# First values in pieces, the head of attention layer 1 inside layer 0, and key columns as sums of products on VectorE

### Which function is being tuned?

```python
h = jnp.maximum(_layernorm(x, axis=-1), 0.0)
x = x + _L0_gnn_ref(h, adj)           # (adj + mask / norm(mask)) @ h / row sum
h = jnp.maximum(_layernorm(x, axis=-1), 0.0)
x = x + _L1_gnn_ref(h, adj, adj, W_sa, a_sa, W_gcnb, b_gcnb, Wa, ba, Wb, bb)
...
# _L1_gnn_ref(x, adj_a, adj_b, ...)
attn_a = jax.nn.sigmoid(jnp.concatenate([type_sum_a, x], axis=1) @ Wa.T + ba)
attn_b = jax.nn.sigmoid(jnp.concatenate([type_sum_b, x], axis=1) @ Wb.T + bb)
h = x @ W_sa
s_left = h @ a_sa[0, :Hd]
s_right = h @ a_sa[0, Hd:]
scores = s_left[:, None] + s_right[None, :]
e = jnp.where(adj_a != 0, jnp.exp(-jax.nn.leaky_relu(scores, 0.01)), 0.0)
```

### What does the change do?

The preparation is cut in four pieces of 8, 5, 7 and 6 blocks (`QUARTERS`); normalising moves from VectorE to ScalarE for the first three of them, and TensorE waits for the piece that a chunk needs, not for all. The first adjacency row is loaded ahead of x, and stores and loads of the loop change their order. The normalised features of a finished block are made and turned a chunk later than before. `right(0)` to `right(2)` and `left(0)`, `left(1)` move into blocks 17 to 22 of layer 0, in unused columns of the banks of the sums. From block 9 on `right` is gone: VectorE makes the three columns of each block by `tensor_tensor_reduce` of the block's features with three rows (`own_columns`, two blocks behind). The row for `s_right` is made once on TensorE, and those for the gates are a new input. `right(4)` to `right(8)` in layer 1 are gone too. The diff, cut to its core:

```diff
+RIGHT_COPIED_AT = {18: 0, 19: 1, 21: 2}
+QUARTERS = [(0, 8), (8, 13), (13, 20), (20, 26)]
...
+FROM_BLOCK = 9
+def columns_done(block):
+    if block >= FROM_BLOCK:
+        return block - FROM_BLOCK + 1 + sum(at <= min(block + 2, NB - 1) - (block + 2 < NB) for at in RIGHT_COPIED_AT)
+    at = next(at for at, g in RIGHT_COPIED_AT.items() if g == block // 3)
+    return at - 2 - FROM_BLOCK + 1 + sum(other <= at for other in RIGHT_COPIED_AT)
+RIGHT_END = NB - FROM_BLOCK + len(RIGHT_COPIED_AT) + 1
...
+        h_later = sb("h_later", [P, NP])
+        scratch = sb("scratch", [P, D])[:]
+        sides = sb("sides", [P, 3, D])
+        norm_shift = sb("norm_shift", [P, NB])
+        h_0 = [tile[:].rearrange("p (b d) -> p b d", d=D) for tile in (s_right, h_later)]
+        a_left, a_right = side[0][:], side[1][:]
...
-            return ps[:, (2, 3, 7, 6)[g] if g < 4 else 7, 0:4 * GB[g]].rearrange("p (b c) -> p b c", c=4)
+            at = MAXW + 16 * (g // 2)
+            return ps[:, g % 2, at:at + 4 * GB[g]].rearrange("p (b c) -> p b c", c=4)
...
+                    if not final:
+                        load_adj_2(half + 1, k, 0)
+                    if b >= 2:
+                        store(half - 1, k)
+                    if b == 14:
                         stored_until(PIECES[2])
                         load_ht_piece(0)
                         load_ht_piece(1)
+                    sp.dma_start(base[k][:], at(base_from, b)).then_inc(s["base_in"][k], 16)
+                    if not final:
+                        load_adj_2(half + 1, k, 1)
+                    if final and k == 1 and n == 0:
...
+                if value < NCH:
+                    last_block = min(NB, (c + 1) * (CW // P)) - 1
+                    pe.wait_ge(s["prep_lo"], next(b1 for b0, b1 in QUARTERS if last_block < b1))
...
-            pe.wait_ge(s["prep_lo"], NB + s["block0"])
...
+            SIDES_AT = {17: [(right, 0)], 18: [(right, 1)], 19: [(left, 0)], 20: [(right, 2)],
+                        22: [(left, 1)]}
+            def layer0(half, k):
+                b = 2 * half + k
+                if b == 3:
+                    both_weights()
+                if b == 17:
+                    pe.wait_ge(first["wts_set"], 2)
+                if b == 7:
+                    pe.wait_ge(first["wts_set"], 1)
+                    pe.wait_ge(first["m_out"], 1)
+                    for i in range(DC):
+                        mm = pe.matmul(ps[:, 0, i * P:(i + 1) * P], scratch[:, i * P:(i + 1) * P], ident[:], start=True,
+                                       stop=True)
+                    mm.then_inc(first["m_mm"], 1)
+                wait_past(pe, s["sums_read"], b - 1 + s["block0"])
+                for c in range(NCH):
+                    if after := chunk_after(half, k, c, by=AHEAD):
+                        turn_row(s, *after, ring=3)
+                    multiply(s, sum_ps[k], values, stream(half, k, c, ring=3), c)
+                    if c == 4 and b in SIDES_AT:
+                        for side_of, g in SIDES_AT[b]:
+                            side_of(g)
+                    if c == 6 and b > 0:
+                        turn_h(s, *previous(half, k))
+            for c in range(AHEAD):
+                turn_row(s, 0, 0, c, ring=3)
+            blocks(pe, layer0)
+            last = GROUPS - 1
...
-            for g in range(4):
-                right(g)
-                if g < 2:
-                    left(g)
-            pe.wait_ge(first["right_out"], 4)
...
-                if g == 0 and 1 <= step < GROUPS - 4 + 1:
-                    right(step + 3)
...
+            def first_features(i):
+                b0, b1 = QUARTERS[i]
                 act.wait_ge(s["prep_h"], i + 1)
-                act.activation(values[:, of_i, 0, :], h_0[i], ACT.Relu).then_inc(s["prep_hi"], HALF_NB)
+                for b in range(b0, b1):
+                    tile = h_0[b // HALF_NB][:, b % HALF_NB, :]
+                    last = act.activation(tile, tile, ACT.Relu, bias=norm_shift[:, b:b + 1], scale=norm[:, b, 3:4])
+                last.then_inc(s["prep_hi"], 1)
+            def first_values(i):
+                b0, b1 = QUARTERS[i]
+                if i < 3:
+                    act.wait_ge(s["prep_hi"], 2 * i + 1)
+                else:
+                    act.wait_ge(s["prep_h"], 4)
+                act.activation(values[:, b0:b1, 0, :], first_h(i), ACT.Relu).then_inc(s["prep_hi"], 1)
...
+                    if b > 0 and c == 5:
+                        normalised_0(s, *previous(half, k))
+                    if b > 1 and c == 0:
+                        ht_copy(s, half - 1, k)
+            for i in range(2):
+                first_features(i)
+                first_values(i)
             for c in range(AHEAD):
                 hi_part(s, stream(0, 0, c, ring=3), c)
+            first_features(2)
+            first_values(2)
+            first_values(3)
...
+            ht_copy(phases[0], *previous(*end))
+            act.wait_ge(phases[0]["turned"], NCH * NB)
+            act.wait_ge(phases[0]["multiplied"], NCH * NB)
+            left_copy(0)
+            normalised_0(phases[0], *end)
+            left_copy(1)
+            ht_copy(phases[0], *end)
+            adj_hi_part(0)
+            value_hi_1(0)
...
+            prep_link = chained(s["prep_chain"], 0)
+            def first_moments(i):
+                b0, b1 = QUARTERS[i]
+                dve.wait_ge(s["x_in"][b0 // HALF_NB], 16)
+                for b in range(b0, b1):
+                    last = dve.bn_stats(norm_parts[:, b, :], h_0[b // HALF_NB][:, b % HALF_NB, :])
+                prep_link(last)
+                for b in range(b0, b1):
                     last = dve.bn_aggr(norm[:, b, 0:2], norm_parts[:, b, :])
...
+                prep_link(last)
+                dve.tensor_scalar(norm[:, b0:b1, 2], norm[:, b0:b1, 1], LN_EPS, None, ALU.add)\
+                   .then_inc(s["prep_var"], 1)
+            def first_shift(i):
+                b0, b1 = QUARTERS[i]
                 dve.wait_ge(s["prep_rstd"], i + 1)
...
+                dve.scalar_tensor_tensor(out=norm_shift[:, b0:b1], in0=norm[:, b0:b1, 0], scalar=-1.0,
+                                         in1=norm[:, b0:b1, 3], op0=ALU.mult, op1=ALU.mult).then_inc(s["prep_h"], 1)
+            def last_features():
+                dve.wait_ge(s["prep_rstd"], 4)
+                for b in range(*QUARTERS[3]):
+                    tile = h_0[1][:, b - HALF_NB, :]
+                    last = dve.tensor_scalar(tile, tile, norm[:, b, 0:1], norm[:, b, 3:4], ALU.subtract, ALU.mult)
                 last.then_inc(s["prep_h"], 1)
...
+            def first_values_lo(i):
+                b0, b1 = QUARTERS[i]
+                dve.wait_ge(s["prep_hi"], 2 * (i + 1) if i < 3 else 7)
+                dve.scalar_tensor_tensor(out=values[:, b0:b1, 1, :], in0=first_h(i), scalar=0.0,
+                                         in1=values[:, b0:b1, 0, :].bitcast(F32), op0=ALU.max, op1=ALU.subtract)\
+                   .then_inc(s["prep_lo"], b1 - b0)
+            def set_weights():
+                dve.wait_ge(first["wts_in"], 10 * 16)
+                link = chained(first["chain"], 0)
+                for i in range(DC):
+                    link(dve.tensor_tensor_reduce(scratch, sa_cols[:, i, 0:D], a_right, 1.0, 0.0, ALU.mult,
+                                                  ALU.add, sa_cols[:, i, D:D + 1]))
+                    link(dve.tensor_tensor_reduce(scratch, sa_cols[:, i, 0:D], a_left, 1.0, 0.0, ALU.mult,
+                                                  ALU.add, st(0, 20 + i)))
+                    dve.tensor_copy(mix_cols[:, i, D:D + 2], gate_cols[:, :, i])
+                    dve.tensor_copy(sa_cols[:, i, D + 1:D + 3], gate_cols[:, :, 2 + i])
+                link(dve.tensor_scalar(left_cols[:, 0, :], ones[:], st(0, 20), None, ALU.mult))
+                dve.tensor_scalar(left_cols[:, 1, :], ones[:], st(0, 21), None, ALU.mult)
+                for i in range(DC):
+                    last = dve.tensor_scalar(scratch[:, i * P:(i + 1) * P], ones[:], sa_cols[:, i, D:D + 1], None, ALU.mult)
+                last.then_inc(first["wts_set"], 1)
+            def key_row():
+                dve.wait_ge(first["m_mm"], 2)
+                dve.tensor_copy(sides[:, 0], ps[:, 0, 0:D]).then_inc(first["wts_set"], 1)
+            def own_columns(half, k):
+                b = 2 * half + k
+                dve.wait_ge(s["h_done"], b + 1)
+                for junk, row_of, column in ((scratch, 0, right_col[:, b:b + 1]), (a_left, 1, gate_h[:, 0, b:b + 1]),
+                                             (a_right, 2, gate_h[:, 1, b:b + 1])):
+                    last = dve.tensor_tensor_reduce(junk, new_h[k][:], sides[:, row_of], 1.0, 0.0, ALU.mult, ALU.add,
+                                                    column)
+                last.then_inc(first["right_out"], 1)
...
+                    if b == 8 and c == 1:
+                        key_row()
```

(140 more changed lines are left out.)

10 lines of the change are left out of this document (removed).

### What does the profiler show before the change?

How to read it: one execution, slowest core, us unless ns; L and a number is a source line. 1 busy time by engine, 2 the same in 40 slices (tenths; PEclk the granted TensorE clock), 3 DMA queues, 4 the chain that set the end, 5 groups by cost and what they waited for, 6 DMA issues and landing times. The chain is left out here.

```text
span 2717.8 us, 44264 instructions
## 1 busy us (share of the span) xinstructions
PE 2583.7 (95%) x15604; PEld 2491.8 (92%) x15604; DVE 1913.2 (70%) x3513; ACT 1536.6 (57%) x2760; POOL 2020.4 (74%) x1315
## 2 busy tenths in 40 slices
PE   3999998999999999999999999999999899999997
PEld 3888888999999978999999889999999889999997
DVE  7677775777777767777776756666667566666676
ACT  4677765666666543444444565555556655555554
POOL 4666655788878746887778968777778777777787
PEclk9999998999999999999999999999999999999999
DMA  5444435233333335233333332333334623333333
GB/s 175 142 165 165 158 131 180 96 105 105 116 112 119 124 112 182 94 111 111 108 129 100 111 131 97 105 105 105 105 103 135 197 78 107 111 115 105 103 106 109
DMA packets 198221, 330.77 MB, mean 122 GB/s; under 512 B 14448, under 2 KB 137840, under 8 KB 194672
## 3 DMA queue, kind: packets, MB, share of 16 engines
q1 hardware_dynamic: 194096, 324.01, 36.8%
q10 hardware_dynamic: 3904, 3.93, 0.4%
HBM read 286.47 MB, written 41.42 MB: 121 GB/s over the span
## 5 line engine op out<-in xcount | busy, mean ns | idle before, releaser
L2262 POOL TENSOR_TENSOR wts_lo<-ring,wts_hi 128x768 fp32r<-128x768 f32 (+1 forms) x351 | 632.1, 1801 | 281.8 <-ACT wts_hi L1523 281.0
L2270 POOL TENSOR_TENSOR ring<-ring,top_m 128x768 f32<-128x768 f32 (+1 forms) x321 | 586.6, 1828 | 50.0 <-ACT top_m L1510 50.0
L1110 PE MATMUL ps<-wts_hi,values 128*128 128x384 f32 (+1 forms) x1404 | 487.8, 347 | 25.9 <-POOL wts_lo L2262 22.8
L1523 ACT ACTIVATE wts_hi<-ring 128x768 fp32r<-128x768 f32 (+1 forms) x351 | 288.0, 821 | 384.1 <-PE ps L1114 372.9
L1071 PE MATMUL ps<-q_hi,keys 128*128 128x384 f32 (+1 forms) x1404 | 478.7, 341 | 10.6 <-DVE ring L1995 4.3
L1112 PE MATMUL ps<-wts_lo,values 128*128 128x384 f32 (+1 forms) x1404 | 468.1, 333 | 0.0
L1114 PE MATMUL ps<-wts_hi,values 128*128 128x384 f32 (+1 forms) x1404 | 467.8, 333 | 0.0
L1072 PE MATMUL ps<-q_lo,keys 128*128 128x384 f32 (+1 forms) x1404 | 467.2, 333 | 0.0
L1073 PE MATMUL ps<-q_hi,keys 128*128 128x384 f32 (+1 forms) x1404 | 466.9, 333 | 0.0
L2020 DVE TENSOR_TENSOR ps<-ps,ring 128x384 f32<-128x384 f32 (+1 forms) x648 | 354.9, 548 | 57.8 <-ACT ring L1485 23.6
L1485 ACT ACTIVATE ring<-ps 128x384 f32<-128x384 f32 (+1 forms) x450 | 214.9, 479 | 190.9 <-PE ps L1073 190.7
(11 more groups left out here) (192 smaller groups left out, 5775.7 us busy)
## 6 DMA issues: line engine op xcount, KB each, us to landing
adj_ring<-in_adj_t SPq DMA_DIRECT2D x312, 384.0 KB, 3.0
adj<-in_adj_t SPq DMA_DIRECT2D x104, 384.0 KB, 3.0
row_in<-in_adj SPq DMA_DIRECT2D x26, 1024.0 KB, 5.3
row_in<-in_adj SPq DMA_DIRECT2D x26, 640.0 KB, 3.9
adj_ring<-in_adj_t_end SPq DMA_DIRECT2D x39, 256.0 KB, 3.1
ht_g<-ht_mid SPq DMA_DIRECT2D x23, 384.0 KB, 4.5
ht_mid<-hto_g SPq DMA_DIRECT2D x16, 384.0 KB, 4.6
keys<-ht_mid SPq DMA_DIRECT2D x32, 192.0 KB, 4.0
```

What stands on the lines that cost most here:

```text
L1110: pe.matmul(bank, values[:, jb, 0, of_d], hi[:, u, 0:wide], start=(jb == 0), stop=False, skip_group_check=True)
L1523: act.activation(wts_hi[:, t % 2, :, 0:GW[t // STEPS]], slot_of(t), ACT.Copy).then_inc(s["hi_done"], 1)
L2262: nc.gpsimd.tensor_tensor(wts_lo[:, t % 2, :, 0:wide], slot_of(t), wts_hi[:, t % 2, :, 0:wide].bitcast(F32), ALU.subtract)\
L2270: nc.gpsimd.tensor_tensor(slot_of(t), slot_of(t), top_m[:, None, 0:GW[g]].broadcast_to((P, 2, GW[g])), ALU.subtract).then_inc(s["subbed"], 1)
```

### How long did it take before?

| what | value |
|---|---|
| median of 3 runs | 2717.91 us (2716.69 to 2719.89) |
| the profiled execution, its own time | 2719.59 us |
| its span | 2717.8 us |
| granted clock, mean | 0.995 |
| PE busy | 2583.7 us, 95% |
| PE load (PEld) busy | 2491.8 us, 92% |
| VectorE (DVE) busy | 1913.2 us, 70% |
| ScalarE (ACT) busy | 1536.6 us, 57% |
| GpSimd (POOL) busy | 2020.4 us, 74% |

### Faster or slower?

The kernel now needs 0.93% less time.

The changed kernel takes 2692.89 us (median of 4 runs, 2690.46 to 2695.77) against 2718.36 us before (median of 4 runs by now, 2716.69 to 2719.89): 25.5 us less, a ratio of 0.9907, 95% interval 0.989 to 0.9924.

What follows compares the result with a forecast made beforehand. The prediction took TensorE to bound the kernel nearly everywhere (95% busy). Its terms, -9 - 8 - 6.5 + 6 + 4 = -13.5 us, gave 2704 us, 8 times in 10 between 2694 and 2712.

Steps and rivals of the forecast that it cites:

- the opening: Start of the kernel: first product with the values at about 36 to 38 us instead of 47.10, net gain about 9 us.
- the passage: From layer 0's last product to layer 1's first: layer 1 gets going about 8 us earlier.
- Taking the column products out of layer 1: Layer 1's first steps: five `right` groups of 1.40 us each leave TensorE, about 6.5 us less.
- the cost inside layer 0: Layer 0: about 6 us for products moved onto TensorE, and 4 us allowed for VectorE's sums.
- the products that move into layer 0: Three `right` groups and two left rows inside layer 0's full TensorE stream: about 6 us more.
- VectorE's sums: Three sums per block from 9 on, about 1.35 us, mostly absorbed by a VectorE pause: 4 us over 17 blocks.
- sketch of a slower outcome: Layer 0's sums delay TensorE 1.35 us in 17 blocks (+23 us), ScalarE's normalisations cancel the opening's gain: 2724 us; slower 0.03.

### Why was the prediction wrong?

**The main cause of the gain** is that TensorE gets its first values 13.1 us earlier, and that work is taken from it in the stages where it sets the time, while what of this work comes back in layer 0 falls into waits and costs nothing. Laid out by the same four events in the traces of both kernels, 9.8 us come from the opening, 7.7 us from the passage to layer 1, 5.8 us from the first group of layer 1, and 2.7 us from layer 0 itself: 26.0 us, against 25.5 us by the medians (2718.36 to 2692.89 us, ratio 0.9907, 0.989 to 0.9924). TensorE stands idle 12.9 us less in the opening and 5.6 us less in layer 0. In the passage its idle time hardly changes (9.4 to 8.9 us) and its work falls from 12.0 to 4.9 us. These shares are read from the traces; neither the opening nor the passage was undone by itself.

**The opening came out near its forecast of 9 us, with two misses that cancel.** The first product was to start at 36 to 38 us instead of 47.10, and block 0 then to run less evenly because later pieces of the values are still being made. It started at 33.96, 13.1 us earlier, and block 0's sum was read 9.8 us earlier (58.25 against 68.02). Block 0 thus gave 3.4 us back, but only 0.8 us of that is waiting (1.95 us after the first product, against 1.17 before). For the rest TensorE ran slower: right behind the wait of 1.95 us, which ends at 46.46, the granted clock fell to 0.50 (48 to 50 us), and the products that start at 34.77 and 35.41 are 0.64 us apart, where such products are 0.36 us apart in block 0 of the kernel before. That the two misses nearly cancel is in part luck.

**The passage came out as forecast.** Forecast 8 us, measured 7.7 to the first attention product. Layer 1's first product starts 7.89 us behind the last block's sum instead of 17.51, which is 9.6 us better: the turning of the last block's features no longer stands behind four groups of `right` and two left rows on TensorE (it starts 3.21 us behind the sum, against 7.96 before), and what follows it is shorter. But the attention parts have less lead then and TensorE waits once more for them (1.69 us).

**Taking the column products out of layer 1 came out near its forecast.** Forecast 6.5 us, and that stage gave 5.8. A key step with its group of `right` took 5.58 us before (442.00 to 447.58), and one without takes 4.24 after. Two smaller things stand beside it: the kernel before still ran its first 2 us of this stage at a granted clock of 0.50, and the changed kernel waits 1.0 us there for the low part of the values.

**The step that failed is the cost inside layer 0.** The prediction said that TensorE bounds the kernel nearly everywhere, charged 6 us for the products that move into layer 0 and 4 us for VectorE's sums, and took no gain there. Measured: 0 for both, and 2.7 us gained, so 12.7 us of the miss lie in this stage.

- TensorE does not set layer 0's pace. A block takes 13.80 us whether a group of `right` stands on TensorE in it or not. With 1.40 us of further products in each of 12 other blocks the kernel took 2692.24 us against 2692.89, though TensorE was then busy 50.00 of 50 us. With 2.73 us in each it took 2721.86, because that is more than the wait of 1.15 us can take in and the granted clock fell as well.
- The pace comes from a loop that passes TensorE only for the turn of a row: ScalarE's high parts and counts, VectorE's sum of counts, GpSimd's root, VectorE's weighing. One more activation of 0.40 us on ScalarE in 17 blocks lengthened each by 0.31 us and the kernel by 5.0 us (2697.84). The mean busy share hid this: ScalarE is busy under four fifths of layer 0, TensorE over nine tenths.
- VectorE's sums lie in its pause. Cut to two features each they left the kernel at 2692.36 us.
- The features made a chunk later, to which the prediction gave no value, shortened the loop. They had stood ahead of the high part of the next row on ScalarE, and with them, their turning and their copy back at their old chunks the period went from 13.80 to 14.02 us and the kernel to 2697.91, 5.0 us more. The Trainium skill says in "PSUM — Partial Sum Buffer", section "Engine vs sequencer instructions", that the queues of ScalarE, VectorE and GpSimd are strict first in, first out. The trace agrees: before the change the high part started 1.12 us behind the turn and behind the features' activation, which had itself waited 2.27 us for VectorE; after it, 0.66 us. The features now stand where ScalarE had waited 0.58 us for the turn of the second chunk.
- One cost in layer 0 is real and was not foreseen: block 5, into which the making of the weights moved (2.9 us on VectorE in the opening before), takes 16.09 us where it took 14.03. It takes half of the later period's gain of 4.0 us back. VectorE makes them from 123.79 to 127.75 us; TensorE waits 1.87 us for the low part that comes behind them, and the granted clock is then 0.50 from 130 to 132 us. That these instructions cause it is read from these rows; it was not tried.

The prediction's sketch of a slower outcome has a slip in its sum: it takes the opening's gain away and names 2724 us, but with -8, -6.5, +6 and +23 us and no gain in the opening the sum is 2732 us. Neither came, as the sums on VectorE cost nothing and the opening kept its gain.

The hint was in the trace of before, between 100 and 400 us (who waited for whom: us in total, times, longest us):

```profile
PE ps L812 <- DVE rows L1738: 26.2, 44, 1.3
```

TensorE waited for VectorE's row about twice in every block. I read it as TensorE at 90% with small losses. Work put ahead of such a wait is free about up to the length of the wait, and a period that is the same in every block belongs to whatever loop the wait comes from.

### What carries over to other kernels?

Before charging work that is moved into a stage, look whether the engine waits there in each turn and for whom: up to about the length of that wait it is free (1.40 us beside a wait of 1.15 here). Past it the rest is paid (2.73 us cost 1.6 in four blocks), and a fall of the clock may come on top (2.7 in the eight others). On an engine that takes its instructions in order, put what nobody waits for behind what starts the next turn, best where the engine waits anyway: moving one 0.60 us activation behind the high part, with the turning and the copy that follow it, was worth 0.22 us in every block. What sets a stage's pace is found by adding a little work, here 0.4 us, to one engine at a time and not by busy shares. And work taken out of a passage is a gain only if it costs nothing where it goes.

### What did the runs show of the hardware?

- The granted clock fell while TensorE was busy without a gap. With 24 products of 3 columns in a row (2.73 us) it was 0.59 over the next 4 us in one block (196 to 200 us), part of them at the lower of its two levels (1.2 against 2.4 GHz), and in the block before that (the products at 178.76) it stayed at 1.00. With 12 in a row (1.40 us) it stayed at 1.00 throughout.
- A subtraction of 128x768 on VectorE took 1.94 us beside one of GpSimd (405.82 to 407.63 us), and the same instruction 0.95 us in the kernel before, while GpSimd stood still. The Trainium skill says in "SBUF — State Buffer", section "SBUF: two separate sides", that a VectorE operation with two SBUF inputs and a GpSimd operation that reads SBUF shut each other out for the whole instruction. The trace agrees: VectorE's ends 0.8 us after GpSimd's does. The kernel before shows the other side: where VectorE's subtraction started first (432.27 us) it took 0.95 us, and GpSimd's, started at 432.37, took 2.54 us instead of 1.81.
